# A two-layer graph network kernel: the first weight matrix is issued by ScalarE's DMA queue

## What was changed

W0's two transfers leave SyncE's stream, where they were the fifth and sixth issue, and become the first two instructions of ScalarE's stream, on ScalarE's own DMA queue. Their semaphores and all waits are as before.

```diff
@@ block.sync
             for h in range(NH):
                 sp.dma_start(x_sb[:, h], x[h * P:(h + 1) * P, :]).then_inc(in_x[h], 16)
             sp.dma_start(ew[:], edge_w).then_inc(in_ew, 16)
-            w0_rows = w0.rearrange("(c p) f -> p c f", p=P)
-            sp.dma_start(raw[:, 0, 0:PC], w0_rows[:, 0:PC]).then_inc(in_w0_first, 16)
-            sp.dma_start(raw[:, 0, PC:DC], w0_rows[:, PC:DC]).then_inc(in_w[0], 16)
             sp.wait_ge(in_w0_first, 16)
             sp.wait_ge(in_w[0], 16)
             sp.dma_start(row_bias[:, 0:1], rows[:, 0:1]).then_inc(in_bias0, 16)
@@ block.scalar
+            w0_rows = w0.rearrange("(c p) f -> p c f", p=P)
+            act.dma_start(raw[:, 0, 0:PC], w0_rows[:, 0:PC]).then_inc(in_w0_first, 16)
+            act.dma_start(raw[:, 0, PC:DC], w0_rows[:, PC:DC]).then_inc(in_w[0], 16)
             for h in range(NH):
                 act.wait_ge(in_x[h], 16)
                 nc.scalar.activation(scratch[:], x_sb[:, h], ACT.Copy, scale=-1.0 / D,
```

## The computation

```python
h = jnp.maximum(_layernorm(x), 0.0)
support = h @ L0_gnn_weight                       # W0, 512x512
adj = zeros((n, n)).at[src, dst].set(1.0) + eye(n)
d = rsqrt(adj.sum(axis=1, keepdims=True))
x = x + (d * adj * d.T) @ support + L0_gnn_bias
h = jnp.maximum(_layernorm(x), 0.0)
# second layer: xn = layernorm(h) * gamma + beta; Chebyshev terms T_k(A) xn, k = 0..4,
# each times its 512x512 matrix, leaky relu of the sum, plus xn @ lin_W.T + lin_b
x = x + second_layer(h, edges, edge_weight)
```

## Baseline

| what | value |
|---|---|
| time, median of 3 | 84.6 us (84.52 to 84.61) |
| profiled execution | 85.18 us, of which the span of the profile is 83.4 us |
| TensorE (PE) busy | 79.8 us, 96% of the span |
| VectorE (DVE) busy | 67.9 us, 81% |
| ScalarE (ACT) busy | 49.7 us, 60% |
| GpSimd (POOL) busy | 14.1 us, 17% |
| share of PE in the chain that ended last | 91% |
| moved by DMA | 14.54 MB, mean 174 GB/s |

### Its profile

The page is one execution under the profiler, slowest core; times in us unless marked ns, Lnnn a source line. Parts: engine busy times, 40 slices in busy tenths (PEclk is TensorE's granted clock), DMA queues, the critical chain, the costliest instruction groups (busy, mean ns, idle before and its releaser), DMA issues.

```text
span 83.4 us, 1200 instructions
## 1 busy us (share of the span) xinstructions
PE 79.8 (96%) x396; PEld 65.3 (78%) x396; DVE 67.9 (81%) x109; ACT 49.7 (60%) x98; POOL 14.1 (17%) x23
## 2 busy tenths in 40 slices
PE   6999999999999999999999999999999999999970
PEld 4579978877888778888888888888888888788960
DVE  2799999958895899999999256960699999999770
ACT  6199999788999699599920198900392230050500
POOL 6100330099037120000000030000000292000000
PEclk9999999999999999999999999999999999999999
DMA  0886278999999998189800570019000000000033
GB/s 15 267 263 227 20 182 240 390 415 389 400 405 394 404 407 263 41 322 325 331 10 0 217 285 1 0 65 404 34 0 8 0 0 0 0 0 0 0 126 126
DMA packets 6805, 14.54 MB, mean 174 GB/s; under 512 B 784, under 2 KB 1040, under 8 KB 6800
## 3 DMA queue, kind: packets, MB, share of 16 engines
q1 hardware_dynamic: 5152, 9.23, 33.7%
q0 software_dynamic: 1648, 5.24, 19.2%
HBM read 9.75 MB, written 0.52 MB: 123 GB/s over the span
## 4 chain that ended last, share of the span: by engine, by line
PE 91%; ACT 3%; issue 1%; DVE 1%; ACTq 0%
PE bank L718 25%; PE bank L775 14%; PE bank L857 13%; PE bank L827 11%; PE bank L668 10%; PE bank L729 5%; PE bank L845 3%; PE bank L680 3%; PE bank L791 3%; ACT wdst_r L311 2%; PE bank L759 2%; PE bank L686 2%; ACT t_hi L375 1%; DVE res L662 1%; PE bank L752 0%
## 5 line engine op out<-in xcount | busy, mean ns | idle before, releaser
L455 DVE TENSOR_TENSOR w_lo<-raw,w_hi 128x1024 fp32r<-128x1024 f32 x14 | 16.5, 1218 | 0.0
L775 PE MATMUL bank<-wdst_r,src_r 128*128 128x512 f32 x64 | 15.4, 391 | 0.0
L311 ACT ACTIVATE wdst_r<-onehot,ew_hi 128x256 fp32r<-128x256 bf16 x32 | 14.1, 504 | 0.1
L775 PEld LDWEIGHTS bank<-wdst_r,src_r 128*128 128x128 f32 x64 | 11.9, 188 | 2.4
L718 PE MATMUL bank<-w_hi,t_hi 128*128 128x512 f32 x44 | 11.1, 393 | 0.2 <-ACT t_hi L375 0.2
L718 PE MATMUL bank<-w_hi,t_lo 128*128 128x512 f32 x44 | 11.0, 389 | 0.0
L303 ACT ACTIVATE w_hi<-raw 128x1024 fp32r<-128x1024 f32 x10 | 10.0, 1055 | 0.0
L718 PEld LDWEIGHTS bank<-w_hi,t_hi 128*128 128x128 f32 x44 | 8.1, 188 | 2.4 <-issue 0.8
L827 PE MATMUL bank<-w_lo,t_hi 128*128 128x512 f32 x40 | 9.9, 389 | 0.0
L718 PEld LDWEIGHTS bank<-w_hi,t_lo 128*128 128x128 f32 x44 | 8.3, 188 | 1.7
L426 DVE TENSOR_TENSOR onehot<-iota,ed 128x512 bf16<-128x512 bf16 (+1 forms) x14 | 9.6, 763 | 0.0
(11 more groups left out here) (111 smaller groups left out, 120.5 us busy)
## 6 DMA issues: line engine op xcount, KB each, us to landing
raw<-wt SPq DMA_DIRECT2D x6, 1024.0 KB, 5.9
src_r<-onehot POOLq DMA_DIRECT2D x2, 1024.0 KB, 10.8
src_r<-onehot POOLq DMA_DIRECT2D x4, 512.0 KB, 6.0
raw<-w SPq DMA_DIRECT2D x2, 512.0 KB, 5.6
w_hi<-wt POOLq DMA_DIRECT2D x1, 1024.0 KB, 9.5
x_sb<-x SPq DMA_DIRECT2D x2, 256.0 KB, 2.9
row_bias<-rows SPq DMA_DIRECT2D x1, 512.0 KB, 10.6
row_bias<-rows SPq DMA_DIRECT2D x1, 256.0 KB, 2.8
```

The source lines that it names most:

```text
L311: nc.scalar.activation(wdst_r[:, c, part], onehot[:, c // QUAD, 1, c % QUAD], ACT.Copy, scale=scale[:, c:c + 1]).then_inc(made, 1)
L455: nc.vector.tensor_tensor(w_lo[slot][:, part], raw[:, s % RAW, part], w_hi[slot][:, part].bitcast(F32), ALU.subtract).then_inc(wlo_made, 1)
L775: mm = nc.tensor.matmul(aw_ps[m][:], src_r[:, c % SRC_RING, m * P:(m + 1) * P], wdst_r[:, c].rearrange("p t n -> p (t n)"), start=c == 0, ...
```

## On the chip

The edit cost 1.6% of the run time.

| | before | after |
|---|---|---|
| time, median of 5 runs each | 84.61 us (84.52 to 85.19) | 86.27 us (86.20 to 86.47) |
| profiled execution | 85.18 us | 86.24 us |
| span of the profile | 83.4 us | 84.4 us |
| DVE's first use of the edge list | 2.54 us | 3.40 us |
| ScalarE's first use of x | 3.96 us | 5.42 us |

The ratio of the times is 1.0162, with a 95% interval of 1.0125 to 1.0198: the change makes the kernel 1.1 to 1.7 us slower. The two profiled executions differ by 1.06 us only, since that of the kernel before was slower than the median of its runs.

A forecast was written before the change was run, and what follows sets the result against it. The prediction took TensorE to bound the kernel where the change acts. Gain nil, x 1.0 us later less 0.6 to spare, edge list and issues adding nothing: 84.6 + 0.4 = 85.0 us, range 84.5 to 85.7.

The forecast's parts named there:

- Nothing on the chain waits for W0; the gain is nil: Chain of waits on TensorE from 0.78 us: SyncE loses two issues no one there waited for, so gain nil.
- ScalarE's two extra issues cost nothing: Start of ScalarE's stream: the two added W0 issues fall into its wait for x and cost nothing.
- x's first half 1.0 us later, less 0.6 us to spare, leaves 0.4 us: First transposes of u: x shares DMA with W0, comes 1.0 us later, has 0.6 to spare; 0.4 us lost.
- The edge list may slip by up to 0.5 us, which overlaps and does not add: Edge list, used from 2.54 us: up to 0.5 us later, overlapping x's delay at the first transposes, adding nothing.
- with almost nothing to spare: Start of TensorE's first counts: VectorE's one-hots need the edge list and feed these counts with almost no slack.
- No gap later could take the delay back: TensorE from 6.9 us on: no gap that could take back the 0.4 us delay.
- the 0.6 us to spare: Before the first transposes at 6.06 us: x arrives at 3.96, u is ready at 5.43, so x has about 0.6 us slack.

## Review

### Why the prediction was wrong

It forecast a loss of 0.4 us, and the ratio says 1.1 to 1.7 us. The main cause is the one it named, 1 MB of W0 in the DMA engines from the first issue on, but it delays both urgent inputs and by more than was priced. In the changed kernel the edge list was first used at 3.40 us (3.63 in a second trace) in place of 2.54, x's first half at 5.42 in place of 3.96, and x's second half landed near 7.4 in place of 4.6. With W0 on the same queue but held until the edge list had landed, the ratio to the kernel before was 1.0004 (0.9967 to 1.0040), and the whole loss was gone.

- "Nothing on the chain waits for W0; the gain is nil": right. SyncE's next issue came at 7.29 in place of 9.11 us, GpSimd's at 7.79 in place of 9.61, and no consumer on TensorE gained by it.
- "ScalarE's two extra issues cost nothing": no run speaks against it. Two added loads of 2 KB each in their place gave 1.0031 (0.9984 to 1.0078).
- "x's first half 1.0 us later, less 0.6 us to spare, leaves 0.4 us": this is the step that failed in the executions first measured. x's first use moved by 1.46 us, and the transposes of u, that stood in the chain at 6.06 us, started at 7.05, 0.99 us late in place of 0.4. The reason is order more than shared rate. By the trace's DMA records the first row of x started at 3.68 us in place of 2.23, when 207 of the 256 pieces of 2 KB of W0's first half were through. Late x alone, with W0's first half put ahead of it on one queue, cost 0.75 us (0.41 to 1.08).
- x's second half was left out, and this is the other part of the same failed step. Two issues of x meet two of W0, and the second waits for nearly all of the megabyte. It came 2.8 us later and reached TensorE through ScalarE's stream: `t_hi` began at 10.80 in place of 8.73 us, and the counts that follow the first products with W0 started 1.28 us late, 12.61 against 11.33. In that trace the chain of waits runs through x's second half, and the edge list is not in it.
- "The edge list may slip by up to 0.5 us, which overlaps and does not add": it slipped by 0.86 and 1.09 us. The overlap held in the first trace of the change, where TensorE, through with its first counts, still waited 0.83 us for u. This step failed in the second (0.09 us), where the chain begins with the edge list. The edge list made 1.09 us late, with x's first half early, cost 1.57 us by itself (ratio 1.0185, 1.0112 to 1.0258), the largest effect of any single part. The prediction had itself read that the one-hots feed the first counts "with almost nothing to spare".
- "No gap later could take the delay back": right but for 0.2 us. A start 1.28 us late became an end 1.07 us late (81.91 against 80.84); before, TensorE had waited 0.2 us for ScalarE's `t_hi` of the second layer, and after it did not.

A late edge list can cost more than its delay through TensorE's pace, which the prediction took as given. In the kernel before, the 12 warm-up matmuls ran without a gap into the first counts; 12 counts took 2.56 us, 213 ns each for 256 columns, which is the 1.2 GHz level, and from 6.9 us on 109 ns, which is the 2.4 GHz level. The trace's record of the granted clock begins where the clock rises, and it fits: 6.78 us there. In the four traces where TensorE had no gap at 3.5 us and ran its first counts at the slower pace, the record begins at 5.86 to 6.78 us. In the three where it idled 0.69 to 0.88 us there and ran them at the slower pace (edge list late alone; half of W0 on ScalarE's queue; the second trace of the change) it begins at 9.00, 9.39 and 9.46 us, and the 12 counts behind the transposes took 1.88 to 1.96 us against 1.31. With x and the edge list late on one queue it idled 0.75 us there; that trace has no such record, but the slower pace still held at 7.56 us, in the transposes, and was over in the counts from 8.62 us on. In the first trace of the change the clock had risen at 3.47 us, ahead of its gap of 0.65 us, and 12 counts took 2.07 us, the one-hots and not TensorE setting the pace. So one kernel, the change, has both: rise at 3.47 us and a time of 86.24 us, rise at 9.46 us and 87.01 us.

The pace also bears on the 0.6 us to spare. The five runs of the kernel before fall into 84.52, 84.60, 84.61 and 85.08, 85.19 us, and the spare time was read from an execution of 85.18 us, whose first counts took 2.56 us. Where such counts took 2.07 us, TensorE waited for u (0.49 us with W0 held until the edge list had landed, x used at 4.29 us). That the lower three are executions with an early rise, and had nearly no time to spare for x, is an estimate from these numbers; no trace of one was taken.

On the sharing the Trainium skill agrees: in "DMA: Bandwidth & Descriptors", section "Issuing engines are not separate DMA queues", transfers started by different engines run on the same 16 DMA engines and interleave, and a second issuer only saves issue time. The section "Queues, rings and completion order" adds that each DMA engine takes turns between the queues that have work for it, a packet of several descriptors at a time. The trace agrees: what was through came in the order of W0's first half, x's first, W0's second, x's second, and the last pieces of W0 and of x were through at 6.7 and 6.9 us.

What stays open is what makes the clock rise early in some executions and late in others. The later rises went with the gap at 3.5 us in each trace that began at the slower pace, but no run set the moment of the rise. With only W0's first half on ScalarE's queue, runs took 85.7 or 86.8 us, and only one of the 86.8 kind has a trace. The Trainium skill, "TensorE: Matmul & The Clock Gate", section "What's actually happening", says that the point of the rise varies between runs of one kernel. The trace agrees, with 3.47 and 9.46 us in two executions of the change.

### What to carry to other kernels

A load moved to an idle engine's queue is not free for the loads on the other queue: first list what the first microseconds wait for, smallest first, and keep bulk data that is not yet needed behind all of it, by order on one queue or by a wait. Price a delayed input at each of its consumers, its second half too. Do not let a small input that feeds the busiest engine hide behind a larger delay on paper: look whether it opens a gap in that engine's start-up. And where the runs of a kernel fall into two groups, see which group the profiled execution belongs to before spare time is read from it.

### What the runs showed of the hardware

- The second queue let W0 overtake. x's second half was issued 0.4 us behind W0's second half and landed 0.15 us behind it, where on one queue the order of issue had held: x first, W0's second half at 9.1 us.
- The turns were long. In the first trace of the change SyncE's queue started no row of x before 3.68 us, while ScalarE's had been moving W0 since 1.88 us; then x's first half, W0's second and x's second followed each other.
- The high rate does not need a second queue. Between 3.5 and 6 us the kernel before moved 290 GB/s and the change 406, but one queue with W0's first half ahead of x also reached 358.
- The granted-clock column does not show the slower pace of the opening. The clock's record begins only at the rise (6.78 us in the kernel before, 9.46 us in the second trace of the change), and the column reads 1.00 ahead of it too, where the chain of waits gives 213 to 228 ns for 256 columns (12 matmuls in 2.56 and in 2.74 us). The table by stretches of the kernel before; its columns are the stretch in us, its sum, PE busy with the number of matmuls, granted clock, DMA share and GB/s:

```profile
3.50:6.00 2.50, 2.50 (x13) 1.00 0.88 290
```

The same view of the change, second trace:

```profile
3.50:6.00 2.50, 1.62 (x8) 1.00 1.05 405
6.00:7.00 1.00, 1.00 (x6) 1.00 0.58 195
...
9.00:10.00 1.00, 1.00 (x9) 1.00 0.81 238
```

Six matmuls are recorded in the microsecond at 6 us and nine in the one at 9 us, in which the clock rose, at the same figure of 1.00.
